# Copies of x in groups of tiles, another order of the second layer's tiles, and the first gather and stores on more queues

### What is the reference?

```python
e = jnp.stack([tbl_f[ids[:, f]] for f in range(39)], axis=1)   # (1024, 39, 16)
def cin(x, Ws, bs):
    h, outs = x, []
    for i, (W, b) in enumerate(zip(Ws, bs)):                   # three layers, 128 outputs each
        z = jnp.einsum('bfd,bgd->bfgd', x, h)
        cur = relu(jnp.einsum('bfgd,fgl->bld', z, W.reshape(39, h.shape[1], 128)) + b[None, :, None])
        if i != 2:
            h, direct = cur[:, :64], cur[:, 64:]
        else:
            direct = cur
        outs.append(direct)
    return jnp.concatenate(outs, axis=1).sum(-1)               # (1024, 256)
h = jnp.concatenate([cin(e, Ws, bs), dense_ctx], axis=1)
h = relu(h @ W_top1 + b_top1)
h = relu(h @ W_top2 + b_top2)
y = h @ W_top3                                                 # (1024, 1)
```

### What was edited?

The copies of `x_shift` are waited for in three groups of tiles (0 to 1, 2 to 3, 4 to 6) and those of `x_quad` in three (0 to 3, 4 to 5, 6 to 9), each with its own semaphore, where before `x_self` and `x_shift` had one for all and `x_quad` one per buffer. `x_self` is copied ahead of `x_shift`. Layer 1 takes its tiles in another order, by way of the turned half from its fourth job on; the kinds stand in the same sequence. In the first chunk the stores are issued by SyncE's and ScalarE's queues, `x_quad`'s second and third group are issued behind the second chunk's stores, and the first gathers take their row numbers from `rows_all` directly, of which three chunks' part is made first. The weights of layers 1 and 2 come packed from the host, in one copy each instead of eight; all are split ahead of layer 0. In every chunk ScalarE's copy of `x_self` stands behind the layer 1 splits but the last.

```diff
@@ -51,18 +51,22 @@
         assert layer == 0 or self.tx + n <= TX
 
 
-GROUPS = {0: "N2 S2 N2 N1",
-          1: "N2 Q2 N2 S2 Q2" + " N2 Q2 S2 N2 Q2",
-          2: "N2 N2 Q2 S2 Q2" + " N2 Q2 S2 N2 Q2"}
+JOBS = {0: "0N2 2S2 4N2 6N1",
+        1: "0N2 2Q2 4N2 10S2 12Q2 14N2 6Q2 8S2 16N2 18Q2",
+        2: "0N2 2N2 4Q2 6S2 8Q2 10N2 12Q2 14S2 16N2 18Q2"}
+SHIFT_ENDS = (2, 4, T0)
+QUAD_ENDS = (4, 6, TX)
 
 
 def layer_jobs(layer):
-    jobs, t = [], 0
-    for g in GROUPS[layer].split():
-        jobs.append(Job(layer, t, int(g[1]), KINDS.index(g[0])))
-        t += jobs[-1].n
-    assert t == (T0 if layer == 0 else T1)
+    jobs = [Job(layer, int(g[:-2]), int(g[-1]), KINDS.index(g[-2])) for g in JOBS[layer].split()]
+    tiles = sorted(t for j in jobs for t in range(j.t0, j.t0 + j.n))
+    assert tiles == list(range(T0 if layer == 0 else T1))
     return jobs
+
+
+def spans(ends):
+    return list(zip((0,) + ends[:-1], ends))
 
 
 def plan():
@@ -176,8 +179,9 @@
         emb_in = [sem(f"emb_in{i}") for i in range(2)]
         x_stored = sem("x_stored")
         x_self_in = sem("x_self_in")
+        x_shift_in = [sem(f"x_shift_in{g}") for g in range(len(SHIFT_ENDS))]
         self_made = sem("self_made")
-        x_quad_in = [sem(f"x_quad_in{i}") for i in range(2)]
+        x_quad_in = [[sem(f"x_quad_in{i}_{g}") for g in range(len(QUAD_ENDS))] for i in range(2)]
         z_made = [sem(f"z_made{k}") for k in kinds]
         hi_made = [sem(f"hi_made{k}") for k in kinds]
         lo_made = [sem(f"lo_made{k}") for k in kinds]
@@ -253,6 +257,15 @@
 
         def x_tiles(j, q):
             return x_quad[q % 2][:, j.tx:j.tx + j.n, :]
+
+        def store_rows(eng, c, slot, first, end, fields):
+
+            for fl in fields:
+                n = min(GATHERS, end - first - fl * GATHERS)
+                dst = bass.AP(x_dram.tensor, c * (XROWS * CH) + (first + fl * GATHERS) * CH,
+                              [[D, BC], [CH, n], [1, D]])
+                eng.dma_start(dst, emb[slot][fl * BC:(fl + 1) * BC, 0:n * D].rearrange(
+                    "b (m d) -> b m d", d=D)).then_inc(x_stored, 16)
 
         block = ctx.enter_context(nc.Block())
 
@@ -263,40 +276,36 @@
             sp.dma_start(bases_sb[:], bases).then_inc(ids_in, 16)
             sp.dma_start(w0_a, w0a).then_inc(w0_in, 16)
             sp.dma_start(w0_b, w0b).then_inc(w0_in, 16)
-            for w, at in ((w1, W_AT[1]), (w2, W_AT[2])):
-                for turned in range(2):
-                    for k in range(QUADS):
-                        n = min(TX, F - k * TX)
-                        g0 = (k + turned) % 2 * R
-                        src = bass.AP(w.tensor, (k * TX * H + g0) * L, [[L, R], [H * L, n], [1, L]])
-                        sp.dma_start(w_all[k * R:(k + 1) * R, at + turned * TX:at + turned * TX + n, :],
-                                     src).then_inc(w_in, 16)
+            for w, at, w_sem in ((w1, W_AT[1], w_in[0]), (w2, W_AT[2], w_in[1])):
+                sp.dma_start(w_all[:, at:at + T1, :], w).then_inc(w_sem, 16)
             for i, b in enumerate((b0, b1, b2)):
                 sp.dma_start(bias[i][:], b.rearrange("(p o) -> p o", o=1)).then_inc(small_in, 16)
 
-            def store_x(c, i, q):
+            def emb_there(i, q):
 
                 wait_apart(sp, emb_in[q % 2], 16 * GATHERS * (QS // 2 * i + q // 2 + 1))
-                for first, end in ((0, F), (F, XROWS)):
-                    for fl in range(FL):
-                        n = min(GATHERS, end - first - fl * GATHERS)
-                        if n > 0:
-                            dst = bass.AP(x_dram.tensor, c * (XROWS * CH) + (first + fl * GATHERS) * CH,
-                                          [[D, BC], [CH, n], [1, D]])
-                            sp.dma_start(dst, emb[q % 2][fl * BC:(fl + 1) * BC, 0:n * D].rearrange(
-                                "b (m d) -> b m d", d=D)).then_inc(x_stored, 16)
-
-            def load_shift(c):
+
+            def store_x(c, q):
+                store_rows(sp, c, q % 2, 0, F, range(FL))
+                store_rows(sp, c, q % 2, F, XROWS, range(WRAPS))
+
+            def load_self(c):
                 for j in range(SPT):
                     rows = slice(j * F, (j + 1) * F)
                     sp.dma_start(x_self[rows], x_rows(0, [[1, F], [1, 1]], c)).then_inc(x_self_in, 16)
-                    sp.dma_start(x_shift[rows].rearrange("p t n -> p (t n)"),
-                                 x_rows(j * T0, [[1, F], [1, T0]], c)).then_inc(x_self_in, 16)
-
-            def load_quad(c, q):
+
+            def load_shift(c, g):
+                t, end = spans(SHIFT_ENDS)[g]
+                for j in range(SPT):
+                    rows = slice(j * F, (j + 1) * F)
+                    sp.dma_start(x_shift[rows, t:end].rearrange("p t n -> p (t n)"),
+                                 x_rows(j * T0 + t, [[1, F], [1, end - t]], c)).then_inc(x_shift_in[g], 16)
+
+            def load_quad(c, q, g):
+                t, end = spans(QUAD_ENDS)[g]
                 for k in range(QUADS):
-                    sp.dma_start(x_quad[q % 2][k * R:(k + 1) * R].rearrange("p t n -> p (t n)"),
-                                 x_rows(k * TX, [[0, R], [1, TX]], c)).then_inc(x_quad_in[q % 2], 16)
+                    sp.dma_start(x_quad[q % 2][k * R:(k + 1) * R, t:end].rearrange("p t n -> p (t n)"),
+                                 x_rows(k * TX + t, [[0, R], [1, end - t]], c)).then_inc(x_quad_in[q % 2][g], 16)
 
             def load_top():
 
@@ -309,17 +318,28 @@
                 sp.dma_start(bt2, b_top2).then_inc(top_in, 16)
                 sp.dma_start(dense, dense_t).then_inc(top_in, 16)
 
-            store_x(0, 0, 0)
+            shift_parts, quad_parts = range(len(SHIFT_ENDS)), range(len(QUAD_ENDS))
+            emb_there(0, 0)
+            store_rows(sp, 0, 0, 0, F, (0, 1))
+            store_rows(sp, 0, 0, F, XROWS, (0,))
             sp.wait_ge(x_stored, X_STORE)
-            load_shift(0)
-            load_quad(0, 0)
-            store_x(1, 0, 1)
+            load_self(0)
+            for g in shift_parts:
+                load_shift(0, g)
+            load_quad(0, 0, 0)
+            emb_there(0, 1)
+            store_x(1, 1)
+            for g in quad_parts[1:]:
+                load_quad(0, 0, g)
             for j in first_jobs:
                 wait_made(sp, j, None)
             sp.wait_ge(x_stored, X_STORE * 2)
-            load_shift(1)
+            load_self(1)
+            for g in shift_parts:
+                load_shift(1, g)
             sp.wait_ge(w0_made, 1)
-            load_quad(1, 1)
+            for g in quad_parts:
+                load_quad(1, 1, g)
 
             def body(i, last):
                 for q in range(QS):
@@ -329,16 +349,20 @@
                         break
                     two_on = not (last and q == QS - 2)
                     if two_on:
-                        store_x(c + 2, i, q + 2)
+                        emb_there(i, q + 2)
+                        store_x(c + 2, q)
                     for j in jobs0:
                         wait_made(sp, j, c)
                     if two_on:
                         wait_apart(sp, x_stored, X_STORE * (c + 3))
-                        load_shift(c + 2)
+                        load_self(c + 2)
+                        for g in shift_parts:
+                            load_shift(c + 2, g)
                     for j in jobs2:
                         wait_made(sp, j, c)
                     if two_on:
-                        load_quad(c + 2, q)
+                        for g in quad_parts:
+                            load_quad(c + 2, q, g)
 
             blocks(sp, body)
 
@@ -351,29 +375,40 @@
         def _(pool):
             pool.sem_inc(lo_made[PSPLIT], RING[PSPLIT])
             pool.wait_ge(ids_in, 32)
-            nc.gpsimd.tensor_tensor(rows_all[:], ids_all[:],
-                                    bases_sb[:].rearrange("p (o m) -> p o m", o=1).broadcast_to([P, CHUNKS, GATHERS]),
-                                    ALU.add).then_inc(rows_made, 1)
-            pool.wait_ge(rows_made, 1)
+
+            def add_bases(first, end):
+                nc.gpsimd.tensor_tensor(
+                    rows_all[:, first:end], ids_all[:, first:end],
+                    bases_sb[:].rearrange("p (o m) -> p o m", o=1).broadcast_to([P, end - first, GATHERS]),
+                    ALU.add).then_inc(rows_made, 1)
 
             def gather_rows(c, q):
 
-                if not (type(c) is int and c < 2):
-                    wait_apart(pool, x_stored, X_STORE * (c - 1))
+                wait_apart(pool, x_stored, X_STORE * (c - 1))
                 nc.gpsimd.tensor_copy(rows_now[q % 2][:], rows_all[:, bass.ds(c, 1), :].rearrange(
                     "p o m -> p (o m)")).then_inc(rows_copied, 1)
-                wait_apart(pool, rows_copied, c + 1)
+                wait_apart(pool, rows_copied, c - 2)
+
+            def gather_piece(rows, slot, m):
```

(82 more changed lines are left out.)

### What does the profiler show before the change?

How to read it: one execution, slowest core, us unless ns; L and a number is a source line. 1 busy time by engine, 2 the same in 40 slices (tenths; PEclk the granted TensorE clock), 3 DMA queues, 4 the chain that set the end, 5 groups by cost and what they waited for, 6 DMA issues and landing times.

```text
span 1275.2 us, 15965 instructions
## 1 busy us (share of the span) xinstructions
PE 1214.3 (95%) x3928; PEld 742.7 (58%) x3928; DVE 1087.4 (85%) x1009; ACT 773.2 (61%) x956; POOL 921.9 (72%) x613
## 2 busy tenths in 40 slices
PE   0489999999999999999999999999999999999998
PEld 0256666666666666666666666666666666666542
DVE  0569999999999999999999999999999999999730
ACT  1246667766666666666666667666666776666521
POOL 6457877777877877778778877778787777755420
PEclk9889999999999999999999999999999999999997
DMA  8887667656665666556766666556666765563100
GB/s 141 162 166 146 122 129 145 138 118 127 129 146 120 127 140 147 123 120 121 148 128 127 131 145 134 123 117 139 133 127 125 146 143 122 119 127 83 37 0 0
DMA packets 97448, 156.96 MB, mean 123 GB/s; under 512 B 74539, under 2 KB 85291, under 8 KB 89558
## 3 DMA queue, kind: packets, MB, share of 16 engines
q1 hardware_dynamic: 87158, 153.85, 58.0%
q0 software_dynamic: 10240, 2.64, 2.4%
HBM read 152.57 MB, written 3.87 MB: 123 GB/s over the span
## 4 chain that ended last, share of the span: by engine, by line
PE 93%; DMA 3%; POOL 2%; issue 1%; SPq 1%; ACT 0%; DVE 0%; ACTq 0%; POOLq 0%
PE ps_layer L640 90%; POOL emb L369 1%; PE self_ps L675 1%; DMA x_shift<-x_rows 1%; DMA emb<-table,rows_now 1%; PE ps_layer L675 1%; PE h_turned L675 1%; PE h_straight L675 1%; DMA x_rows<-emb 1%; SPq L286 1%; POOL z_lo L381 0%; DVE z_nat L555 0%; DMA bases_sb<-bases 0%; ACT z_pool L466 0%; ACT x_quad L466 0%
## 5 line engine op out<-in xcount | busy, mean ns | idle before, releaser
L381 POOL TENSOR_TENSOR z_lo<-z_pool,z_hi 128x1024 fp32r<-128x1024 f32 x256 | 609.5, 2393 | 208.2 <-ACT z_hi L431 203.9
L640 PE MATMUL ps_layer<-z_nat,w_all 128*128 128x512 f32 (+1 forms) x1344 | 622.2, 595 | 49.1 <-DVE z_nat L555 49.1
L640 PE MATMUL ps_layer<-z_hi,w_hi 128*128 128x512 f32 (+1 forms) x832 | 433.6, 521 | 5.0 <-ACT z_hi L431 5.0
L431 ACT ACTIVATE z_hi<-z_pool 128x1024 fp32r<-128x1024 f32 x256 | 270.5, 1057 | 251.7 <-DVE z_pool L555 246.6
L640 PEld LDWEIGHTS ps_layer<-z_nat,w_all 128*128 128x128 f32 (+1 forms) x1344 | 254.8, 190 | 273.5 <-issue 246.0
L369 POOL DMA_INDIRECT emb<-table,rows_now x320 | 306.9, 959 | 95.6 <-issue 57.0
L640 PE MATMUL ps_layer<-z_hi,w_lo 128*128 128x512 f32 (+1 forms) x832 | 329.6, 396 | 0.0
L640 PE MATMUL ps_layer<-z_lo,w_hi 128*128 128x512 f32 (+1 forms) x832 | 262.1, 396 | 0.5 <-POOL z_lo L381 0.5
L555 DVE TENSOR_TENSOR z_nat<-x_quad,h_straight 128x1024 f32<-128x1024 f32 x128 | 152.8, 1214 | 85.4 <-ACT h_straight L442 83.2
L640 PEld LDWEIGHTS ps_layer<-z_hi,w_hi 128*128 128x128 f32 (+1 forms) x832 | 157.7, 190 | 94.2 <-issue 54.1
L640 PEld LDWEIGHTS ps_layer<-z_hi,w_lo 128*128 128x128 f32 (+1 forms) x832 | 157.6, 189 | 87.3 <-issue 61.5
(11 more groups left out here) (46 smaller groups left out, 304.6 us busy)
## 6 DMA issues: line engine op xcount, KB each, us to landing
x_quad<-x_rows SPq DMA_DIRECT2D x128, 640.0 KB
x_shift<-x_rows SPq DMA_DIRECT2D x96, 546.0 KB
x_self<-x_rows SPq DMA_DIRECT2D x96, 78.0 KB
emb<-table,rows_now POOLq DMA_INDIRECT x320
x_rows<-emb SPq DMA_DIRECT2D x160, 20.0 KB
w_all<-w SPq DMA_DIRECT2D x12, 160.0 KB, 7.0
w_all<-w SPq DMA_DIRECT2D x4, 144.0 KB, 7.2
x_rows<-emb SPq DMA_DIRECT2D x32, 18.0 KB
```

The lines of the kernel that those rows point to most:

```text
L381: nc.gpsimd.tensor_tensor(part(z_lo, job, c, q), z_of(job, c, q), part(z_hi, job, c, q).bitcast(F32), ALU.subtract).then_inc(lo_made[PSPLI ...
L431: nc.scalar.activation(part(z_hi, job, c, q), z_of(job, c, q), ACT.Copy).then_inc(hi_made[kind], 1)
L640: return nc.tensor.matmul(ps[bank][:], w[0:rows, at + t, :], v[0:rows, t, :], start=first and j is jobs[0] and t == 0, stop=last and j is ...
```

### What were the times without the change?

| | |
|---|---|
| median of 3 runs | 1270.29 us |
| the profiled execution's own time | 1277.06 us |
| span of the profiled execution | 1275.2 us |
| TensorE busy | 1214.3 us (95%) |
| VectorE busy | 1087.4 us (85%) |
| ScalarE busy | 773.2 us (61%) |
| GpSimd busy | 921.9 us (72%) |
| TensorE's share of the chain that ended last | 93% |
| moved by the DMA queues | 156.96 MB, mean 123 GB/s |
| mean granted TensorE clock | 0.989 of full speed |

### What was expected?

TensorE was taken to bound the kernel once fed, so only the first 75 us could be won; earlier copies and layer starts summed to a gain of 13 us, giving 1257 us, range 1249 to 1265 us.

### What happened to the run time?

Change in run time: -1.4%.

The changed kernel took 1253.3 us (median of 4 runs, 1252.06 to 1257.26) against 1270.75 us (median of 4, 1269.92 to 1277.64). The ratio is 0.9856, with a 95% interval of 0.9816 to 0.9897: 1.4% faster, 17.5 us by the medians. The profiled execution took 1252.06 us, its span was 1250.0 us, and its mean granted TensorE clock was 0.996, against 0.989 in the profile before.

What follows compares the result with a forecast made beforehand.

Steps and rivals of the forecast that it cites:

- the gain of 13 us: Whole kernel: the sum of the savings at the start, some of which could go to a slower TensorE clock.
- TensorE bounds the steady part, and all is won in the first 75 us: Steady window of 74 us: TensorE busy for 74.00; at the start it waits 49.1 us, then 5.0 us once more.
- The copies come forward by 2.5 us, by one copy less on GpSimd and stores on two queues: First chunk: dropping a copy of the row numbers and sharing stores between two queues brings the copies forward 2.5 us.
- The first group takes 6 to 8 us, layer 0 starts near 33 us and 11 earlier: First chunk: the first group is 702 of 1872 KB, so 6 to 8 of 16 us remain; layer 0 starts near 33.
- Layer 1 starts near 47 us but is held by the `x_quad` groups that stand behind the second chunk's stores: First chunk: layer 1 starts near 47 us, before at 55.50, then is held by x_quad groups behind the second chunk's stores.
- Everything remains a chain of transfers; the second chunk's last group lands near 70 us, and TensorE is through layer 1 near 66 us where it was near 80: Second chunk's copies: volume unchanged, first group near 62 us, last near 70; TensorE through layer 1 near 66, before near 80.
- Waits for the turned half below 0.5 us a chunk, inside the slack: Steady part: turned half wanted after three products instead of five; waits under 0.5 us per chunk, within VectorE's 5 us slack.
- The rival, that 0.9 us a chunk would reach TensorE: Steady part: waits and small copies cost TensorE 0.9 us in 32 chunks, about 1286 us; slower by over 1%: chance 0.05.

### Why was the prediction right, and which of its steps were not?

The forecast was 1257 us with a range of 1249 to 1265, and the kernel took 1253.3 us. Direction and place were right; the gain of 13 us was too small by about 5. Times below are read where TensorE begins layer 0 of a chunk. From the third chunk on a chunk costs the same in both kernels, so the start of the third chunk's layer 0 tells what was gained. It moved from 119.32 to 100.64 us, by 18.68.

**The main cause.** The largest single part of the gain, about half of it, comes from a tie between two chunks that was cut on ScalarE. In the kernel before, ScalarE copied the second chunk's `x_self` only when the whole of its `x_shift` had landed, ahead of the last splits of the first chunk's layer 1. It sat idle for 9.51 us, and TensorE ran dry in the middle of that layer for 5.00 us. Two runs show it, one from either side. With this tie alone put back into the changed kernel, ScalarE waited 12.03 us, TensorE 7.56 us, and TensorE began the third chunk's layer 0 at 112.17 us instead of 100.64: 11.53 us of the gain of 18.68 gone. That is one execution; by the shortest spans of the two kernels it is 8.2 us, by the medians (1260.62 against 1253.3) 7.3. With the tie alone cut in the kernel before, 6.47 us were won, although the copies landed no earlier (73.33 against 72.55 us). The part alone gives less for two reasons in the traces. TensorE's dry spell that it removes is shorter there, 5.00 us against 7.56. And of the 8.10 us won at the second chunk 1.6 were lost again by the third, where VectorE had waited 3.34 us for the whole of `x_shift`. So the tie is worth 6.5 to 11.5 us by these marks, and all the other parts together 7.2 to 12.2, by which of the two is taken first.

**TensorE bounds the steady part, and all is won in the first 75 us**: right. Between the third chunk and the last both kernels need 1049.80 us, 36.20 a chunk. The first matmul came 16.66 us earlier (28.71 against 45.37), the third chunk's layer 0 18.68.

**The copies come forward by 2.5 us, by one copy less on GpSimd and stores on two queues**: mis-sized, for another reason than the forecast's, and of little worth. The first stores came 4.7 us earlier (23.07 to 18.35), and SyncE's first copies of `x` 5.9 us (27.16 to 21.26). The term that was left out is the packing of the weights. With the weights back in rows of 512 bytes the stores were issued at 22.85 us and the copies at 26.36, so that what the forecast named gave, beside the short rows, 0.2 and 0.8 us of it. From 9 to 13 us, while the weights were copied in both kernels, the queues moved 197 GB/s with rows of 512 bytes and 381 GB/s with rows of 10 KB. Yet with the short rows the third chunk began only 0.36 us later. The second chunk's copies were issued at 45.86 against 45.63 us all the same. The Trainium skill, "DMA: Bandwidth & Descriptors", section Specifications, gives 512 bytes as the least transfer for line rate. Here rows of exactly that size ran at about half the rate of the long ones, and the measurement decides.

**The first group takes 6 to 8 us, layer 0 starts near 33 us and 11 earlier**: the transfer was right (issued at 21.26, first product at 27.35, 6.1 us), and the start was 16.7 us earlier, since the issue was earlier than forecast too. But an earlier first product is not what pays. When VectorE waited for all groups first, its first product moved by 7.8 us and the end of its first layer 0 by 2.9 us, since with groups it stops twice for the later ones; the next layer's input, `h_straight`, moved by 0.8 us (44.01 to 44.82). All the groups together are worth 6.16 us, most of it by those of `x_quad`: without them layer 1 started at 51.85 us instead of 44.91.

**Layer 1 starts near 47 us but is held by the `x_quad` groups that stand behind the second chunk's stores**: it started at 44.91 us and was not held. VectorE ran through it without a wait, because the new order asks for the last group three products later; in the old order it waited 3.37 us, and the third chunk began 1.83 us later. Issuing all of `x_quad` ahead of the stores changed the third chunk's start by 0.62 us, to the better.

**Everything remains a chain of transfers; the second chunk's last group lands near 70 us, and TensorE is through layer 1 near 66 us where it was near 80**: this is the step that failed in its reason. It was through at 63.68 us where it had been at 83.13. The forecast saw ScalarE's hold of 9.51 us, but counted TensorE's 5.0 us wait only as a consequence of late copies. It was a matter of ScalarE's order: with the tie alone cut in the kernel before, that wait was gone with the copies as late as ever. And 8.10 us were won at the second chunk, not 5.0: in the kernel before the clock granted to TensorE was 0.57 from 72 to 78 us, around the end of the pause, with the tie alone cut it was 1.00 from 66 to 84. The copies were also sooner than forecast: VectorE's wait for the last group of the second `x_shift` ended at 63.42 us, not near 70. And the starting point was read too low: the kernel before began the second chunk's layer 0 at 83.13 us, not near 80. These 3.1 us and the 2.3 at the other end (63.68 against 66) make the 19.45 us measured at this mark out of the forecast's 14. That the total still fell into the range is in part luck: the time of the copies, the hold of layer 1 and the part of the tie were each off.

**Waits for the turned half below 0.5 us a chunk, inside the slack**: right. VectorE waited 14.2 us over 31 chunks, 0.46 each, and TensorE's steady chunk stayed at 36.20 us. The rival, that 0.9 us a chunk would reach TensorE, did not come.

**The parts need not add up.** At the third chunk's layer 0, putting back the tie costs 11.53 us, waiting for all groups 6.16, the old order 1.83, the short rows of the weights 0.36, and the old place of `x_quad` -0.62: 19.26 together beside the 18.68 gained. The near agreement should not be leaned on, since the tie gave 6.47 alone and each figure is from one execution. Why the second chunk's `x_shift` has landed by 62 to 65 us in the variants of the changed kernel and only at 72.55 before was not isolated: neither the earlier stores nor the place of `x_quad` explains it. The grouped copies, the second chunk's gather landing at 38.67 instead of 43.05 us, and the gap in the transfers before 57.3 us are left as candidates.

### What carries over to other kernels?

At the start of a pipeline, look at which engine waits in its own program order for something it needs only later. Here a short copy that waited for a long transfer, placed ahead of work that was ready, held up ScalarE and with it VectorE and TensorE. Splitting its semaphore and moving it cost nothing that shows later: with this part alone the kernel took 1049.94 us from the third chunk to the last, against 1049.80. Waiting by groups paid where the later groups had landed by the time they were wanted (`x_quad`, with the new order of the tiles), and hardly where the engine stopped for them in the middle of the layer (`x_shift`: first product 7.8 us earlier, result 0.8). Where the steady part is fixed, the start of one late layer on the bounding engine is a far sharper measure than the total time.

### What did the runs show of the hardware?

The granted clock can cost several us, here a third of what the change wins. In the final part of the program TensorE makes short pauses, of 1.76 and 0.78 us in both profiles, and in some executions its clock falls there. Two windows at the same distance from the end, in the profile before (13 us from 1247) and after (13 us from 1222), with the granted clock behind the busy times:

```profile
1247.00:1260.00 13.00, 13.00 (x15) 4.19 (x15) 0.00 (x0) 0.69 (x1) 0.00 (x0) 0.50 0.00 0
```

```profile
1222.00:1235.00 13.00, 12.22 (x26) 3.56 (x25) 0.00 (x0) 1.69 (x3) 0.00 (x0) 1.00 0.00 0
```

At 0.50, which is 1.2 GHz, 15 matmuls fill the window; at 1.00, 2.4 GHz, 26 take 12.22 us. The same work, from one product of the final network to another, in the profile before and after:

```profile
1247.03 2.08 PE L675 MATMUL h_turned<-sum,x_shift 128*128 128x512 f32 x2
...
1261.37 1.02 PE L675 MATMUL ps_layer<-sum,x_shift 128*128 128x512 f32 x2
```

```profile
1228.35 1.12 PE L720 MATMUL h_turned<-sum,x_shift 128*128 128x512 f32 x2
...
1236.10 1.02 PE L720 MATMUL ps_layer<-sum,x_shift 128*128 128x512 f32 x2
```

From the start of the first to the start of the last it is 14.34 us against 7.75: 6.6 us, as much as the whole difference between the two final parts. From the last chunk's layer 0 to the end the profiles need either 99.5 to 99.6 us (the changed kernel, the one with the tie put back, and the kernel before with the tie alone cut), 102.8 us (the old order of tiles), or 106.1 to 107.8 us (the kernel before, all groups waited for first, the weights in short rows, and `x_quad` ahead of the stores). The unchanged kernel's spans show a like distance, 1268.6 us at a mean clock of 0.996 and 1275.2 at 0.989, beside its range of 1269.92 to 1279.03 us; that the clock makes all of that range is not shown.

The clock also acts at the start. From 36 to 42 us the changed kernel's TensorE, which had waited 3.19 us until 36.96, was granted 0.55, and the last six matmuls of the first layer 0, a group of 2.73 us before, took 5.33 us. The kernel before has such stretches too, 0.65 from 54 to 60 us and 0.57 from 72 to 78, each with a pause of TensorE in it or ahead of it; what they cost on balance was not measured. The Trainium skill, "TensorE: Matmul & The Clock Gate", section What's actually happening, names two levels, 1.2 and 2.4 GHz. The stretches at 0.50 and 1.00 agree with them.

The shorter runs of the grouped copies changed the queues' load without changing the steady time: in the steady window the share of busy DMA engines fell from 0.66 to 0.60 at 133 GB/s in both, with 7220 packets in place of 5647. The runs that keep the groups' copies show 0.58 to 0.61 there, and the kernel before with the tie alone cut, whose copies are whole, 0.64. That the smaller copies load the engines less was not expected, and no run changes them alone.
